# A one-hot compare of 36 tiles on VectorE, made as four compares of nine tiles

**Trace summary.** How to read it: one execution, slowest core, us unless ns; L and a number is a source line. 1 busy time by engine, 2 the same in 40 slices (tenths; PEclk the granted TensorE clock), 3 DMA queues, 4 the chain that set the end, 5 groups by cost and what they waited for, 6 DMA issues and landing times. The chain is left out here.

```text
span 5687.0 us, 104090 instructions
## 1 busy us (share of the span) xinstructions
PE 4853.6 (85%) x33120; PEld 4207.3 (74%) x33120; DVE 3465.0 (61%) x11432; ACT 972.7 (17%) x2154; POOL 3096.3 (54%) x3023
## 2 busy tenths in 40 slices
PE   6888886898999999999998179999999999999944
PEld 2333334888888888888887179999998999999934
DVE  3222224676667766766764678777777777777620
ACT  1111110111111111111111012222222222222211
POOL 0000004777777777777774077666666666666411
PEclk9999997999889998999998589999999999999967
DMA  3333333333333333333333334554554545554434
GB/s 151 125 125 129 133 129 123 106 106 107 106 106 105 107 105 106 106 107 105 106 106 92 119 106 120 151 142 142 147 153 142 144 142 147 151 142 142 139 94 107
DMA packets 376983, 699.83 MB, mean 123 GB/s; under 512 B 103400, under 2 KB 249584, under 8 KB 370128
## 3 DMA queue, kind: packets, MB, share of 16 engines
q0 software_dynamic: 154416, 394.55, 25.3%
q1 hardware_dynamic: 201328, 188.78, 10.9%
q10 hardware_dynamic: 21168, 115.61, 5.2%
HBM read 536.78 MB, written 156.86 MB: 122 GB/s over the span
## 5 line engine op out<-in xcount | busy, mean ns | idle before, releaser
L629 POOL DMA_INDIRECT ring<-table,idx x1617 | 1661.3, 1027 | 1347.2 <-DVE idx L866 856.2
L699 POOL DMA_INDIRECT arena<-table,far_idx x1176 | 1149.5, 977 | 867.7 <-DVE far_idx L1377 521.5
L1831 PE MATMUL ps_seg<-onehot,ring 128*128 128x64 f32 x6468 | 854.9, 299 | 103.7 <-DMA ring<-table,idx 103.4
L1831 PEld LDWEIGHTS ps_seg<-onehot,ring 128*128 128x128 f32 x6468 | 849.2, 216 | 109.7 <-issue 62.3
L2029 PE MATMUL ps_y<-arena 128*128 128x128 f32 x4704 | 621.7, 285 | 18.6 <-DMA arena<-table,far_idx 14.3
L2017 PE MATMUL ps_y<-ring,acc 128*128 128x128 f32 x4900 | 612.0, 275 | 0.0
L2029 PEld LDWEIGHTS ps_y<-arena 128*128 128x128 f32 x4704 | 588.5, 201 | 21.8 <-DMA arena<-table,far_idx 15.0
L2017 PEld LDWEIGHTS ps_y<-ring,acc 128*128 128x128 f32 x4900 | 580.0, 192 | 0.0
L1798 PE MATMUL ps_seg<-arena,hT 128*128 128x512 f32 x1176 | 541.1, 611 | 0.0
L1870 PEld LDWEIGHTS ps_y<-arena 128*128 128x128 f32 x3528 | 432.5, 198 | 101.6 <-DVE arena L992 85.5
L1870 PE MATMUL ps_y<-arena 128*128 128x102 f32 x3528 | 440.0, 281 | 62.2 <-DVE arena L992 62.0
(11 more groups left out here) (315 smaller groups left out, 6508.8 us busy)
## 6 DMA issues: line engine op xcount, KB each, us to landing
table<-arena ACTq DMA_DIRECT2D x49, 2048.0 KB, 6.6
w_sb<-in_ew SPq DMA_DIRECT2D x106, 512.0 KB, 4.7
onehot<-in_ew SPq DMA_DIRECT2D x106, 512.0 KB
ring<-table,idx POOLq DMA_INDIRECT x1617
arena<-table,far_idx POOLq DMA_INDIRECT x1176
w_sb<-sorted_d SPq DMA_DIRECT2D x106, 132.5 KB, 3.6
xa<-in_x SPq DMA_DIRECT2D x49, 128.0 KB, 5.2
xb<-in_x SPq DMA_DIRECT2D x49, 128.0 KB
```

The source lines that it names most:

```text
L629: pool.indirect_dma_start(ring[:, s, t, :], None, table0, bass.IndirectOffsetOnAxis(ap=idx[:, s, t:t + 1], axis=0)).then_inc(l0["rows"][s] ...
L699: pool.indirect_dma_start(far_rows[:, n, :], None, table1, bass.IndirectOffsetOnAxis(ap=far_idx[:, n:n + 1], axis=0)).then_inc(x_rows[c // ...
L1831: ins = pe.matmul(ps_sum[s][:, k * WIN:(k + 1) * WIN], ring[:, s, t, k * P:(k + 1) * P], onehot[:, s, t, :], start=(t == 0), stop=(t == TG ...
```

**Old kernel.**

| What | Before |
|---|---|
| Time, median of 3 runs | 5709.28 us (5704.43 to 5715.72) |
| The profiled execution's own time | 5688.81 us |
| Its span | 5687.0 us |
| TensorE busy (matmuls) | 4853.6 us, 85% |
| VectorE busy | 3465.0 us, 61% |
| GpSimd busy | 3096.3 us, 54% |
| Mean granted TensorE clock | 0.916 of full speed |
| Gathers of the second part (line 629): first and last start | 908.9 and 3061.1 us |
| Bucket compares (line 958): number, mean | 49, 2071 ns |

**Computes.**

```python
x = x + gnn0(layernorm(x), weight, edge_weight1, src, dst, edge_type)   # message: table[rel, src] * norm, summed by dst
x = x + ffn0(layernorm(x))            # half of the nodes, by top-k of a router
x = x + gnn1(layernorm(x), src, dst, edge_weight)   # sums of neighbours, two products
x = x + ffn1(layernorm(x))            # 8 experts, top 2
```

**Change tried.** The compare of a block's 36 tiles with the bucket iota was one VectorE instruction in `rank_begin`. It is now one instruction for each split of nine tiles. The first two of a block are made where the whole was made, at the end of the step before; the third is made after split 0 of the block's own step, the fourth after split 1, each ahead of the add of a window. TensorE's rank matmuls wait for their own split's compare alone, and `rank_split` on VectorE waits for it too.

```diff
                 dve.wait_ge(t_cl, i + 1)
-
-                wait(dve, t_rank, SPLITS * i)
-                dve.tensor_tensor(in_bucket[:, :, :], iota_b[:, :].unsqueeze(1).broadcast_to([P, VISIT, BUCKETS]),
-                                  in_block.unsqueeze(2).broadcast_to([P, VISIT, BUCKETS]),
+                return first
+
+            def rank_compare(i, k):
+
+                tiles = slice(SPLIT * k, SPLIT * (k + 1))
+                wait(dve, t_rank, SPLITS * (i - 1) + k + 1)
+                dve.tensor_tensor(in_bucket[:, tiles, :], iota_b[:, :].unsqueeze(1).broadcast_to([P, SPLIT, BUCKETS]),
+                                  in_block[:, tiles].unsqueeze(2).broadcast_to([P, SPLIT, BUCKETS]),
                                   ALU.is_equal).then_inc(t_oh, 1)
-                dve.wait_ge(t_oh, i + 1)
-                return first
...
                 dve.wait_ge(t_rank, m + 1)
+                dve.wait_ge(t_oh, m + 1)
...
                 rank_split(i, 0, first)
                 for s in range(1, SLOTS):
+                    rank_compare(i, s + 1)
                     add_window(i, s)
...
                     rank_begin(i + 1)
+                    rank_compare(i + 1, 0)
+                    rank_compare(i + 1, 1)
...
                 rank_begin(0)
+                rank_compare(0, 0)
+                rank_compare(0, 1)
                 step0(0)
...
             def rank_tiles(i, k):
                 m = SPLITS * i + k

-                pe.wait_ge(t_oh, i + 1)
+                pe.wait_ge(t_oh, m + 1)
```

More of the change, by code:

```diff
@@ L1039, in block0 @@
                 for k in range(SPLITS):
+                    rank_compare(b, k)
+                for k in range(SPLITS):
                     rank_split(b, k, first)
```

**After the run.** The edit saved 1.2% of the run time.

The changed kernel takes 5642.91 us (median of 6 runs, 5634.32 to 5651.88) beside 5708.07 us for the kernel before in the same comparison (5698.2 to 5736.81). The ratio is 0.9876, with a 95% interval of 0.9852 to 0.9900: faster by 65 us in the medians, against 57 us predicted. The profiled execution after has a span of 5639.5 us, 47.5 us less than the one of before.

What follows compares the result with a forecast made beforehand. GpSimd's gathers were taken to set the pace of the second part. About 1.4 us a step, 69 us in all, less 0.25 us a step for new phases, gave a gain of about 57 us, to 5652 us (5620 to 5690).

Steps and rivals of the forecast that it cites:

- The cause: Second part: a gather begun during a VectorE tensor_tensor with two SBUF operands is held to its end; about 1.67 us a step.
- The hold by the whole compare: End of each step: the whole compare was said to cost the gathers about 1.67 us a step, 49 times.
- The first of the four parts: End of the step before: it holds the same gather to about 1815.6, a cost of 0.2 to 0.3 us.
- The two parts that follow a rank compare: Right after line 992, while the gather it released still runs and before a 0.87 us TensorE wait: nearly free.
- The new phases: Gathers now start at other moments against lines 987 and 992; 0.25 us a step taken off the gain.
- TensorE and VectorE have slack: Second part: the add of a window waits for the matmuls, so only faster gathers count; no size given.
- The strongest way to the other side: Gathers begin early in line 992, four times a step, 0.6 us more each: 1.0 us a step lost, 5758 us.

**Why the prediction was right.**

**The cause was the one forecast.** GpSimd's gathers pace the second part, and a gather that begins while VectorE runs a tensor_tensor with both operands in SBUF is held until that ends. With the whole compare of 2.07 us, one gather in each of 49 steps took up to 2.63 us instead of 0.95; that cost 78.4 us. With the four parts of 0.63 us it costs 12.2. The proof is the compare left whole, in its place and as long, with one operand in PSUM: the hold fell from 78.4 to 0.2 us and the time from 5715.2 to 5650.2 us. A second useless compare added 2.07 us a step to VectorE, 101 us in all, and the time rose by 22.5 us alone: VectorE's own time is mostly off the path.

**The terms of the sum.** The hold by the whole compare was put at 1.67 us a step, from one step of the trace, and is 1.60 (78.4 / 49): in 36 steps the caught gather began 0.26 to 0.27 us into the compare and lost 1.68 us, in the other 13 it began 0.53 to 0.74 us into it and lost 1.37. The first of the four parts was put at 0.2 to 0.3 us, and all four cost 0.25 (12.2 / 49). The two parts that follow a rank compare were put at nearly nothing, and the timeline after shows why: their gather is already running. The new phases, that is, the moments at which gathers now begin against VectorE's other operations, were given 0.25 us a step and cost 0.33 (16.2 / 49) at the field products and rank compares of the four splits. That makes 1.02 us a step, 50 us, where 57 were forecast, and the last gather did start 49.7 us earlier in the first trace after than in the first of before.

**The part not foreseen.** The medians differ by 65 us, not 50. The prediction held that TensorE and VectorE have slack and that after the start nothing but the holds stops the gathers. For TensorE it gave no row: that VectorE waits for the matmuls shows VectorE's slack alone. It is true of the execution whose trace it read, 5688.8 us, which was faster than all the other runs of that kernel. In a second trace of it, at 5741.9 us and on another chip than the experiments, the holds were no larger (132.0 us beside 135.4), but GpSimd waited 66 us for indices, about 50 of them new time, and the last gather started 46.6 us later. In stretches at half the clock TensorE had fallen behind: 28 of its 147 sums took over 9 us instead of 5, beside 19 in the first trace and 10 and 13 in the two of the changed kernel. Two traces of the changed kernel have less than 1 us of index waits, and its runs lie between 5634 and 5652 us, where those of the kernel before lie between 5691 and 5748. The 15 us above the holds fit this, but no run isolates it. So it is in part luck that the forecast of 57 us lies near the measured 65: what it priced gave 50, and something that it did not price fits the rest. With the compare whole and its operand in PSUM the index waits were there, 49.7 us beside 15 slow sums; with the four parts made back to back at the end of a step they were 0.3 us beside 11. With the compare made twice 25 sums were slow, yet the gathers, held longer, waited for only 7.0 us. So the cut into parts, for each of which TensorE waits alone, may be what avoids the waits, or the pace of the gathers against TensorE's; that stays open, with one trace of each.

**The strongest way to the other side** was that gathers now begin early in the rank compare of every split, 0.6 us more each time. That was priced at 2.4 us a step. What came of it is 0.33 us, about a seventh.

**What to carry to other kernels.**

When GpSimd issues indirect gathers back to back, look in the timeline for long ones, and at which VectorE operation ends just before they do. If it has two operands in SBUF, its length is paid by the gathers even where VectorE has time to spare: cut it, put the pieces right behind an operation that has just held a gather, or keep one operand in PSUM. Look at what runs right ahead of it as well: an operation that itself waits for a gather to end makes it begin where it catches the next gather early, and for longest. Trace the same kernel twice before pricing a change by its slack, since two executions of one kernel lay 53 us apart here, most of it in waits that the first trace did not have.

**What the runs showed of the hardware.**

A gather that is held for 0.15 us or more ends 0.81 to 0.84 us after the VectorE operation that held it, out of its usual 0.95, and one that began just ahead of the operation is not held: the index seems to be read in the first 0.1 to 0.15 us, an estimate from these two numbers. Between two operations back to back the gather goes through: with the compare made twice the caught gather took 2.62 us, and not the 4 us of both. The Trainium skill (SBUF — State Buffer, Who interferes with whom) also tells of a probe in which tensor_tensor did not stall a DMA; here, for gathers that take their indices from SBUF, it does (2.62 us instead of 0.95), so the rule there on GpSimd instructions that read SBUF is the one that fits.

VectorE's tensor_tensor operations, for their part, are not seen to wait for a gather: in the first trace of the kernel before, the 194 rank compares that began while a gather was running took 1358 to 1361 ns. But a tensor_scalar is. The one that makes the 36 bucket values, right ahead of the compare, took 0.46 to 0.48 us in 36 of 49 steps, ending 4 to 14 ns after the gather that was running, and 0.23 to 0.24 in the other 13; no run shows why it went free there. With its result written to PSUM, it took 0.24 to 0.26 us in 48 of 49 steps. One of the 36, from the first trace of the kernel before:

```profile
1732.68 0.95 POOL L629 DMA_INDIRECT ring<-table,idx  x1 [0.30 <-issue]
1733.17 0.46 DVE L953 TENSOR_SCALAR arena<-arena,block_base 128x36 bf16 x1
1733.67 2.07 DVE L958 TENSOR_TENSOR arena<-iota_b,arena 128x1836 bf16<-128x1836 bf16 x1
1733.94 2.63 POOL L629 DMA_INDIRECT ring<-table,idx  x1 [0.30 <-issue]
```

So in these 36 steps the compare begins just as a gather has ended, and catches the next one near its own start, 0.26 to 0.27 us in. They are the steps that lost 1.68 us each.

An operation of the size of one part with one operand in PSUM, the product of the ranks with the compare's result (0.62 us, four a step), held no gather for more than the scatter of the records: 0.06 us over the whole of the first trace of the kernel before.

The granted clock fell to half in the second part while TensorE was nearly always busy: in the second trace of the kernel before it was 0.50 over a sum of 44 matmuls that took 9.53 us, and 1.00 over one of 5.02, with TensorE busy throughout both. With the compare whole and one operand in PSUM, TensorE waited 1.04 and 1.55 us for VectorE ahead of a sum of 44 matmuls that then took 9.53 us; two steps later the same two waits stood ahead of one that took 5.04. So these waits alone do not explain the fall, and no run here does. The two are TensorE's levels of 1.2 and 2.4 GHz, and what the lower one costs is the 4.5 us between them.
